# All expert pieces of a layer on VectorE, with a new order of the work

## The diff under test

GROWN, `grow`, `weigh_grown` and the buffer `grown` are gone, so that all twelve pieces take `weigh`, and every `up` waits for the eighth step of `top2`. The offsets of the schedule are other numbers. FILL goes from 0 to 0.55: where the schedule has TensorE idle for over GAP (1.0 us) and a bank is free, 55% of the gap is filled with products of constants whose result nobody reads. The steps of the rotation table now count as using the port that VectorE and GpSimd share in the schedule.

```diff
-GROWN = ((0, 0), (1, 0), (2, 0))
-LOOK = 0.01
-STAGGER = [[-186.01, -389.65, -298.96, -94.68, 232.53, 37.6, -94.98],
+LOOK = 0.02
+STAGGER = [[31.84, -4.67, 27.58, -6.5, 9.03, 5.03, 1.33],
...
-WEIGH_GROWN = gp(1.27) | vec(0.68, True)
...
-                add("up", (n, t, j), pe(0.055 * (last - first)), [("low", n), ("gate", n) if (t, j) in GROWN else ("top2", (n, EARLY))], fills=[("up", n, t, j)])
-                if (t, j) in GROWN:
-                    add("grow", (n, t, j), act(0.6), [("up", (n, t, j))], takes=[("up", n, t, j)])
-                    add("weigh_grown", (n, t, j), WEIGH_GROWN, [("grow", (n, t, j)), ("top2", (n, TOP2_STEPS - 1))])
-                else:
-                    add("weigh", (n, t, j), WEIGH[j], [("up", (n, t, j)), ("top2", (n, TOP2_STEPS - 1))], takes=[("up", n, t, j)])
+                add("up", (n, t, j), pe(0.055 * (last - first)), [("low", n), ("top2", (n, EARLY))], fills=[("up", n, t, j)])
+                add("weigh", (n, t, j), WEIGH[j], [("up", (n, t, j)), ("top2", (n, TOP2_STEPS - 1))], takes=[("up", n, t, j)])
...
-FILL = 0.0
+FILL = 0.55
...
-            todo[me] = ({engine: Cost(us, us + 0.08)}, [("signs",)] * (name == "sign_means"), [("signs",)] * (name == "signs"))
+            todo[me] = ({engine: Cost(us, us + 0.08, name == "table")}, [("signs",)] * (name == "sign_means"), [("signs",)] * (name == "signs"))
...
-        grown = [sb(f"grown{b}", [P, len(GROWN), T]) for b in range(B)]
...
-            def grow(b, arg):
-
-                n, t, j = arg
-                y = read(act, b, "up", n, t, j)
-                release(nc.scalar.activation(grown[b][:, GROWN.index((t, j)), :], y[:], ACT.Relu), b, "up", n, t, j)
...
-            def weigh_grown(b, arg):
-                n, t, j = arg
-                taken(pool, b, "up", n, t, j)
-                taken(pool, b, "logits", n)
-                h, g, weights = weigh_views(b, arg)
-                nc.gpsimd.tensor_tensor(h, g, weights, ALU.mult).then_inc(done["weigh_grown"][POOL][b], 1)
```

More of the change, by code:

```diff
@@ L55 @@
 EARLY = 7
-GROWN = ((0, 0), (1, 0), (2, 0))
 LEVELS = 9
 HOP = {"tensor": 0.11, "scalar": 0.035, "vector": 0.035, "pool": 0.07, "sync": 0.1}
-LOOK = 0.01
-STAGGER = [[-186.01, -389.65, -298.96, -94.68, 232.53, 37.6, -94.98],
[L62 to L104, removed]
[3 rows of a table removed]
[L108 to L127, removed]
-        3): (78.64, 106.7, 90.89, 96.76), ("table", 4): (-183.73, -163.86, -157.56, -127.85), ("table", 5):
-        (40.96, -6.85, -8.02, 37.3), ("table", 6): (277.87, 265.67, 253.79, 259.67)}
@@ new lines @@
+LOOK = 0.02
+STAGGER = [[31.84, -4.67, 27.58, -6.5, 9.03, 5.03, 1.33],
+           [20.84, 11.08, 9.32, 6.5, 27.48, 21.25, 13.9],
+           [-2.28, -11.98, -15.41, -18.61, -12.28, 10.8, 14.31],
+           [27.07, 39.31, 11.89, 10.98, 13.5, 15.3, 10.32]]
+BOOST = {"stats": -7.42, "moments": 16.35, "root": 41.92, "turn": -0.23, "evacuate": 0.37, "ffn": -8.85, "residual":
+         -0.24, "normalise": 1.22, "ssm_in": 9.7, "ssm_rotate": 23.8, "ssm_sum": -15.23, "ssm_scan": -3.31,
+         "ssm_back": -29.25, "ssm_out": -3.66, "shared_up": 18.06, "shared_relu": 3.26, "shared_square": 39.34,
+         "gate": 10.41, "gate_exp": 6.94, "top2": 7.92, "low": 7.27, "up": -3.88, "weigh": 22.95, "hidden_turn":
+         -7.62, "square": -1.29, "down": -15.24, "residual_half": -4.22, "query": -16.38, "query_below": 8.63,
+         "query_exp": 36.9, "query_phi": -1.14, "key_value": 7.45, "key_below": -0.9, "key_exp": 4.41,
+         "key_phi": 8.59, "sums": 11.15, "head_mask": -18.8, "apply": 34.12, "den": -30.9, "den_inverse": 18.2,
+         "divide": -6.01, "o_turn": -6.71, "o_evacuate": -20.18, "wo": 24.91, "store": 4.7, "sign_means":
+         -54.34, "signs": 16.97, "constants": -13.95, "table_base": -20.61, "table_bound": -40.36, "table_root":
+         45.89, "table_first": -6.25, "table": 16.07, "up_weights": -5.61, "shared_weights": 26.88,
+         "down_weights": -13.87, "warm": 4.69}
@@ new lines @@
+FINE = {("stats", 0): (-48.58, -38.81, -35.05, -47.03), ("stats", 1): (-1.65, 7.17, 17.69, 8.91), ("stats", 2): (1.89,
+        2.7, 19.23, 3.59), ("stats", 3): (1.89, 10.12, 34.12, 12.73), ("stats", 4): (3.2, -12.02, -7.77,
+        -16.11), ("stats", 5): (-2.29, -9.86, 1.91, 0.14), ("moments", 0): (-5.19, -15.54, -42.45, -32.44),
+        ("moments", 1): (-11.82, -21.17, -23.61, -18.78), ("moments", 2): (-51.87, -44.15, -41.07, -67.39),
+        ("moments", 3): (15.19, 8.71, 8.49, 10.03), ("moments", 4): (-19.06, -25.13, -26.49, -20.9), ("moments",
+        5): (8.68, 2.64, 6.65, 12.95), ("root", 0): (-5.9, 8.92, 12.34, 6.87), ("root", 1): (-11.28, -20.89,
+        -1.76, -13.56), ("root", 2): (0.7, 0.09, -0.61, -4.81), ("root", 3): (13.35, -21.01, -1.64, 7.78),
+        ("root", 4): (-42.99, -41.6, -37.43, -40.95), ("root", 5): (-9.57, -4.24, 15.1, -15.75), ("turn", 0):
+        (-20.69, -23.27, 3.55, -14.74), ("turn", 1): (-5.26, 16.98, -0.04, 0.01), ("turn", 2): (6.11, 7.97,
+        32.03, 17.61), ("turn", 3): (2.02, 3.9, -14.68, 3.34), ("turn", 4): (-9.02, -1.82, -2.51, -0.88),
+        ("turn", 5): (18.0, 25.83, 21.64, 18.85), ("evacuate", 0): (-2.63, -20.05, -11.69, -1.05), ("evacuate",
+        1): (-28.29, -27.11, -31.88, -23.48), ("evacuate", 2): (27.3, -1.04, 16.89, 21.17), ("evacuate", 3):
+        (-21.6, -34.62, -32.92, -37.42), ("evacuate", 4): (-7.64, 4.94, -11.84, -3.26), ("evacuate", 5):
+        (-44.41, -50.9, -47.09, -48.75), ("ffn", 0): (41.54, 58.19, 41.64, 57.51), ("ffn", 2): (-21.95, -5.2,
+        -3.11, 0.53), ("residual", 0): (28.26, -4.33, 25.56, 1.5), ("residual", 1): (1.09, -17.95, -30.53,
+        0.37), ("residual", 2): (0.83, -11.19, -14.0, -12.34), ("residual", 4): (2.3, 1.0, 6.11, 5.34),
+        ("normalise", 1): (-1.64, -14.54, -0.79, -6.92), ("normalise", 3): (-21.76, -20.1, -13.52, -10.91),
+        ("normalise", 4): (28.37, 25.96, 14.64, 20.04), ("normalise", 5): (-40.87, -50.36, -27.77, -40.14),
+        ("ssm_in", 1): (22.78, 16.89, -7.69, 8.55), ("ssm_rotate", 1): (-1.92, 13.73, 9.71, -2.31), ("ssm_sum",
+        1): (0.66, -2.23, 37.68, 21.32), ("ssm_scan", 1): (12.59, -6.15, 21.47, 14.69), ("ssm_back", 1): (-29.8,
+        -17.46, -18.34, -29.93), ("ssm_out", 1): (-13.67, -9.73, -12.93, -16.31), ("shared_up", 3): (-4.86,
+        2.42, -13.56, 2.69), ("shared_up", 5): (15.11, 13.7, -3.84, 24.47), ("shared_relu", 3): (-35.46, -17.44,
+        -25.38, -11.27), ("shared_relu", 5): (-4.72, -23.56, -16.42, -30.66), ("shared_square", 3): (-21.58,
+        -25.46, -38.12, -39.04), ("shared_square", 5): (16.52, 6.4, 25.46, 31.17), ("gate", 3): (12.1, -10.01,
+        9.28, 9.03), ("gate", 5): (-2.87, -7.94, -6.79, -10.97), ("gate_exp", 3): (-6.83, -16.14, -13.73,
+        -15.85), ("gate_exp", 5): (-1.99, -0.38, 0.35, 1.39), ("top2", 3): (-11.38, -20.4, -21.7, -11.51),
+        ("top2", 5): (61.75, 70.21, 46.24, 29.2), ("low", 3): (24.23, 41.97, 28.97, 17.62), ("low", 5): (-28.73,
+        -19.77, -5.13, -0.36), ("up", 3): (-5.69, -7.91, -6.43, -5.5), ("up", 5): (-13.68, -6.04, -11.46,
+        -13.64), ("weigh", 3): (-4.04, 13.34, -0.2, -3.54), ("weigh", 5): (24.17, 23.16, 27.35, 32.04),
+        ("hidden_turn", 3): (27.29, 26.02, 30.41, 24.51), ("hidden_turn", 5): (6.67, 2.5, 10.07, 6.8),
+        ("square", 3): (3.3, 0.3, 17.54, 0.48), ("square", 5): (-48.96, -53.46, -46.57, -50.08), ("down", 3):
+        (-5.28, -5.99, -23.64, -5.0), ("down", 5): (-37.72, -35.75, -24.33, -28.72), ("residual_half", 3):
+        (20.91, -0.49, 27.75, -3.34), ("residual_half", 5): (20.19, -2.05, -6.86, -0.91), ("query", 4): (0.15,
+        -3.6, -5.23, 11.79), ("query_below", 4): (-35.82, 15.21, -3.34, -16.61), ("query_exp", 4): (48.5, 58.74,
+        51.09, 49.71), ("query_phi", 4): (-1.87, 13.37, 10.63, 5.51), ("key_value", 4): (3.77, 14.61, 16.72,
+        13.25), ("key_below", 4): (25.15, 25.74, 27.43, 46.54), ("key_exp", 4): (-13.71, -12.02, -15.2, -25.51),
+        ("key_phi", 4): (33.99, 49.22, 34.65, 39.52), ("sums", 4): (1.04, 23.17, 3.73, -3.68), ("head_mask", 4):
+        (10.74, 14.15, -4.42, 11.75), ("apply", 4): (-8.71, -14.2, 0.22, -6.74), ("den", 4): (-7.97, -9.28,
+        -0.35, -10.45), ("den_inverse", 4): (-20.3, -4.9, -2.67, -19.29), ("divide", 4): (-13.61, -17.99,
+        -15.57, -12.34), ("o_turn", 4): (1.69, 5.81, -2.7, -10.28), ("o_evacuate", 4): (-12.05, -13.11, -2.65,
+        -10.88), ("wo", 4): (-23.74, -28.65, -20.8, -26.94), ("store", 6): (6.74, 39.43, 13.01, 53.28),
+        ("table_base", 0): (10.45, -7.58, 0.46, -17.7), ("table_bound", 0): (6.32, 11.5, -4.04, 5.68),
+        ("table_root", 0): (-0.39, 22.12, 25.46, 13.9), ("table_first", 0): (18.27, -2.92, 20.54, -2.12),
+        ("table", 0): (-15.68, -25.41, -23.06, -15.81), ("table", 1): (5.7, -14.43, 9.45, -12.42), ("table", 2):
+        (31.54, 37.69, 26.16, 35.38), ("table", 3): (-2.14, 4.37, 4.85, -4.1), ("table", 4): (9.36, -8.92,
```

(33 more changed lines are left out.)

## The program it belongs to

```python
x = x + 0.5 * sign_ffn(layernorm(x))      # layer 0
x = x + ssm(layernorm(x))                 # layer 1
x = x + 0.5 * sign_ffn(layernorm(x))      # layer 2
x = x + 0.5 * moe(layernorm(x))           # layer 3
x = x + linear_attention(layernorm(x))    # layer 4
x = x + 0.5 * moe(layernorm(x))           # layer 5

def moe(x):
    scores = sigmoid(x @ gate_w.T)
    _, sel = top_k(scores + expert_bias, 2)
    routed_in = x[token] * scores[token, sel]           # score weighs the input
    h = square(relu(bf16(routed_in @ w_up[expert].T)))  # 176 hidden values for each expert
    routed_out = h @ w_down[expert].T
    hs = square(relu(x @ shared_w_up.T))
    return sum_of_two(routed_out) + hs @ shared_w_down.T
```

## The kernel as it stood

| what | value |
|---|---|
| time, median of 3 runs | 175.52 us (175.26 to 175.6) |
| the profiled execution | 175.71 us, its span 173.8 us |
| busy TensorE / VectorE / ScalarE / GpSimd | 157.7 / 141.8 / 115.4 / 92.0 us |
| share of the span | 91% / 82% / 66% / 53% |
| mean granted TensorE clock | 0.979 of full speed |
| granted clock, slices 4 to 6 of 40 (13.0 to 26.1 us), in tenths | 8, 5, 8 |
| chain that ended last, by engine | PE 69%, DVE 13%, POOL 7%, issue 5%, ACT 4% |

### Its profile

How to read it: one execution, slowest core, us unless ns; L and a number is a source line. 1 busy time by engine, 2 the same in 40 slices (tenths; PEclk the granted TensorE clock), 3 DMA queues, 4 the chain that set the end, 5 groups by cost and what they waited for, 6 DMA issues and landing times.

```text
span 173.8 us, 4258 instructions
## 1 busy us (share of the span) xinstructions
PE 157.7 (91%) x1425; PEld 121.6 (70%) x1425; DVE 141.8 (82%) x534; ACT 115.4 (66%) x220; POOL 92.0 (53%) x165
## 2 busy tenths in 40 slices
PE   6872878598999979999999999999999999999992
PEld 1771635485397767867688887778877887868891
DVE  0899989999898999965699993599848996868770
ACT  3757150356695379899979695577796588488181
POOL 2342467875802637760860398637843855852600
PEclk9998589999999999999999999999999999999999
DMA  5980000000000000000000000000000000200012
GB/s 152 331 330 2 0 0 4 0 0 2 0 2 4 2 4 0 2 4 0 0 4 0 4 0 4 2 0 0 4 2 0 13 23 4 60 30 4 16 48 62
DMA packets 5317, 4.86 MB, mean 28 GB/s; under 512 B 432, under 2 KB 4784, under 8 KB 5296
## 3 DMA queue, kind: packets, MB, share of 16 engines
q1 hardware_dynamic: 5152, 4.37, 7.6%
q10 hardware_dynamic: 144, 0.22, 0.4%
HBM read 3.54 MB, written 1.05 MB: 26 GB/s over the span
## 4 chain that ended last, share of the span: by engine, by line
PE 69%; DVE 13%; POOL 7%; issue 5%; ACT 4%; DVEq 0%; POOLq 0%
PE bank L769 9%; PE bank L742 9%; PE bank L722 9%; PE bank L641 5%; PE bank L688 4%; PE bank L707 4%; PE bank L788 4%; PE bank L754 4%; PE bank L675 3%; DVE stats L1155 3%; PE bank L760 3%; PE bank L811 2%; PE bank L711 2%; PE bank L826 2%; PE bank L798 2%
## 5 line engine op out<-in xcount | busy, mean ns | idle before, releaser
L1274 DVE SCALAR_TENSOR_TENSOR work<-bank,picked 128x512 bf16<-128x512 f32 (+1 forms) x72 | 42.4, 624 | 3.3 <-PE bank L722 3.0
L934 ACT ACTIVATE work<-bank 128x1024 bf16<-128x1024 bf16 x32 | 32.5, 1030 | 11.2 <-PE bank L742 11.2
L1035 POOL TENSOR_TENSOR work<-grown,picked 128x512 bf16<-128x512 f32 x24 | 24.5, 1040 | 19.3 <-ACT grown L927 10.7
L742 PE MATMUL bank<-ident_b,work 128*128 128x128 bf16 x352 | 26.4, 219 | 1.0 <-DVE work L1274 1.0
L742 PEld LDWEIGHTS bank<-ident_b,work 128*128 128x128 bf16 x352 | 21.6, 98 | 6.6 <-DVE work L1274 2.4
L722 PE MATMUL bank<-up_w,xl 128*128 128x512 bf16 (+1 forms) x96 | 26.1, 362 | 0.0
L1155 DVE BATCH_NORM_STATS2 stats<-x 128x6 f32<-128x128 f32 x96 | 22.0, 281 | 4.7 <-DMA x<-in_u 4.5
L1007 POOL TENSOR_SCALAR rstd<-moments 128x4 f32<-128x4 f32 x24 | 6.2, 260 | 35.7 <-DVE moments L1160 35.2
L769 PE MATMUL bank<-down_w,work 128*128 128x128 bf16 x352 | 24.2, 219 | 0.5 <-ACT work L934 0.5
L896 ACT ACTIVATE xn<-x,rstd 128x128 f32<-128x128 f32 x34 | 14.4, 488 | 15.2 <-POOL rstd L1016 15.1
L769 PEld LDWEIGHTS bank<-down_w,work 128*128 128x128 bf16 x352 | 21.6, 98 | 3.3 <-ACT work L934 0.7
(11 more groups left out here) (125 smaller groups left out, 313.7 us busy)
## 6 DMA issues: line engine op xcount, KB each, us to landing
x<-in_u SPq DMA_DIRECT2D x4, 256.0 KB, 4.4
out<-x SPq DMA_DIRECT2D x8, 128.0 KB, 1.8
pack_up<-in_up SPq DMA_DIRECT2D x1, 704.0 KB, 6.8
pack_down<-in_down SPq DMA_DIRECT2D x1, 704.0 KB, 8.1
pack_ssm<-in_ssm SPq DMA_DIRECT2D x1, 320.0 KB, 5.3
pack_attention<-in_attention SPq DMA_DIRECT2D x1, 256.0 KB, 8.1
pack_moe<-in_moe SPq DMA_DIRECT2D x1, 229.0 KB, 6.9
pack_first<-in_first ACTq DMA_DIRECT2D x1, 216.0 KB, 3.4
```

What stands on the lines that cost most here:

```text
L742: last = nc.tensor.transpose(y[:, P * k:P * (k + 1)], hid[b][:, t, P * u:P * (u + 1)], ident_b[:])
L934: ins = nc.scalar.activation(hidT[b][:, g, 0:E, :], y.rearrange("p (u c) -> p u c", u=E), ACT.Square)
L1035: nc.gpsimd.tensor_tensor(h, g, weights, ALU.mult).then_inc(done["weigh_grown"][POOL][b], 1)
L1274: release(nc.vector.scalar_tensor_tensor(out=h, in0=u, scalar=0.0, in1=weights, op0=ALU.max, op1=ALU.mult), b, "up", n, t, j)
```

## Expected

TensorE was taken to bound the kernel where the change acts. The sum 175.5 + 2 + 1.5 - 1.5 gave 177.5 us, taken as 177.0 us for better placing in the first 60 us; range 171.8 to 182.5 us.

## On the chip

The kernel now needs 4.0% more time.

| | before | after |
|---|---|---|
| time, median | 175.56 us (4 runs, 175.26 to 176.18) | 182.63 us (4 runs, 182.26 to 183.19) |
| ratio | | 1.0402, 95% interval 1.0379 to 1.0425 |
| profiled execution, its span | 175.71, 173.8 us | 183.19, 181.0 us |
| busy TensorE / VectorE / ScalarE / GpSimd | 157.7 / 141.8 / 115.4 / 92.0 us | 163.6 / 153.3 / 103.7 / 76.6 us |
| products that only fill gaps | 7 | 35 |

The kernel is 7.1 us slower. Of the 35 filling products the trace holds 34. The lower half of the table was read from VectorE's residual instructions, matched with the order in which the kernel issues them: on the mean of the streams, 4.8 us are lost by the end of the SSM layer, which the last stream leaves at 60.4 us, before the changed kernel's first expert product, whose weights TensorE loads at 60.9 us.

What follows compares the result with a forecast made beforehand.

Steps and rivals of the forecast that it cites:

- TensorE bounds the kernel, and what delays it is paid: Where the change acts, TensorE is busy for 20.00 us of 80 to 100 us; VectorE is the next fullest engine.
- VectorE rises by 24 pieces of 0.685 us to about 158 us: VectorE gains 24 whole pieces, 16.4 us, rising from 141.8 to about 158 us, as much as TensorE's 157.7 us.
- That load costs 2 us by overflow in the first expert layer and 1.5 us by small gaps: Between 50 and 100 us, 8.2 us of pieces overflow VectorE's 6.5 us free; second expert layer: TensorE gaps of 1 to 2 us.
- Filling keeps the clock up and wins back 1.5 us: Products in early gaps keep TensorE's clock up for ssm_in and neighbouring products; half the possible gain counted, 1.5 us.
- The new order can place work better in the first 60 us, 0.5 us less: Better placing of work in the first 60 us lowers the forecast from 177.5 to 177.0 us.
- The way to a faster kernel, 173.0 us: Filling wins back the whole clock dip, 2.5 us; VectorE's added work fits its 32 us idle; chance of faster 0.38.

## Afterwards

### Why the prediction was right in its direction and short in size

The forecast was 177.0 us, slower, with a range of 171.8 to 182.5 us. Measured were 182.63 us, 7.1 us slower than the kernel before (175.56 us) and outside the range. The main cause, as far as the runs separate it, is the new order of the work, not VectorE's load. With the three pieces back on ScalarE and GpSimd in the new order the kernel still took 181.8 us, 6.2 us more than before. With the old offsets put back for layers 0 to 2 (and in part another order behind them) the changed kernel took 180.1 us, 2.6 us less; with the added pieces then cut to 8 of 512 columns it took 178.8 us, another 1.3 us less; the last 3.3 us stay with the order of the expert and attention layers and with what the expert products wait for. The order is not bad by itself: with all pieces moved to VectorE in the old order the kernel took 185.5 us, so for these pieces the new order wins 2.9 us. It is slower only than the old order with the pieces that the old order was made for.

That the direction came out right was partly luck. The forecast of a slower kernel rested on 3.5 us for VectorE's load, against 2.0 us of gain from filling and from the order. The load measured 0.9 to 1.3 us and the filling nothing; most of the loss lies in the order, which the forecast had counted as a gain.

- **TensorE bounds the kernel, and what delays it is paid: right.** At 60 us TensorE has 114.9 instead of 109.4 us of work left, and is 95 to 96% busy from there to the end in both kernels. That backlog is 5.6 of the 7.2 us by which the span, 181.0 us, is longer.
- **VectorE rises by 24 pieces of 0.685 us to about 158 us: nearly.** It rose from 141.8 to 153.3 us. The pieces took 0.682 us each; four rotations (0.676 us each) and two sums (0.758 us each) of the SSM layer, 4.2 us, went over to GpSimd.
- **That load costs 2 us by overflow in the first expert layer and 1.5 us by small gaps: mis-sized.** With the pieces cut to 8 of 512 columns and every order kept, the changed kernel fell by 0.9 us, to 181.7 us, and with the old early order by 1.3 us. Putting the pieces back on ScalarE and GpSimd in the new order gave 0.8 us. The 2 us were 8.2 us of pieces against 6.5 us of free VectorE time in the old order's stretches, which makes 1.7 and not "at least 2"; in the new order the streams reach the expert layer late, and VectorE is only 15.9 of 20 us busy from 40 to 60 us. From 60 to 100 us it is busy for 39.1 of 40 us, and even so the pieces' time is worth no more than that.
- **Filling keeps the clock up and wins back 1.5 us: wrong.** The filling products ended at 17.9 us and the next real product began at 22.6 us. In the profiled execution TensorE's clock fell to its lower level, 1.2 GHz, at 20.1 us for 10.2 us, where it had been at 16.3 us for 6.8 us before the change; the other three executions had a mean granted clock of 0.979 to 0.981, like the profiled one before (0.979). Without filling the time was the same, 182.7 us; filled to 21.7 us the clock held at 2.4 GHz and the time was 182.0 us. The old dip had little to win back. In the kernel before the first rotation could not start before the rotation table was ready at 22.1 us, and over 34 of its executions those with a mean granted clock of 0.971 had a median of 175.9 us, those with 0.990 one of 175.5 us. By the Trainium skill ("TensorE: Matmul & The Clock Gate", section "Why this matters for your kernels") idle gaps between bursts of products lower the clock. Most traces agree: the dip came in a gap of 4.7 us, and with filling to 21.7 us no gap over 1.1 us was left in that stretch and no dip came. One does not: filled to 22.8 us, with no gap over 1.1 us in that stretch either, the clock fell at 25.3 us for 3.4 us.
- **The new order can place work better in the first 60 us, 0.5 us less: wrong, and the step that failed most clearly.** The SSM layer ended on average at 49.1 instead of 44.3 us. The first stream's statistics for this layer were done at 18.8 instead of 12.3 us, between the steps of the rotation table, so that its first rotation started at 26.6 instead of 22.2 us; what that alone costs was not tried. And GpSimd got all eight rotations back instead of four, and three sums instead of one, in one queue with the roots: it is busy for 18.88 instead of 9.75 us of 40 to 60 us, and the chain of waits stays on it from 37 to 59.7 us. With these eight rotations cut to 8 columns (and the gaps filled further, for the clock) the time fell by 1.8 us; the kernel before, with its four cut, gained nothing (176.8 us, 175.8 us beside it). Counted as 0.5 us of gain, the order of layers 0 to 2 was worth about 2.6 us of loss.
- **The way to a faster kernel, 173.0 us, with the added work in VectorE's idle time at no cost and 2.5 us won from the clock:** its half on VectorE was nearly true (0.9 us), its half on the clock was not.
- **What was left out:** a grown piece did more than spare VectorE. Its product by the up weights could run before the choice of experts was done, and ScalarE could free the bank without waiting for that choice. The weights of the first expert product were loaded at 48.6 us before and are loaded at 60.9 us now, and at 57.8 us with the old order in layers 0 to 2. Moved to VectorE in the old order, with these products put off as the change has it, the pieces cost 9.9 us (185.5 us): about half as work that TensorE still has at 60 us (114.1 instead of 109.4 us), half as idle time behind it (9.4 instead of 4.4 us). How much of this is the later start, the later release of the banks or VectorE's added time was not measured.

What stays open: of the last 3.3 us, how much a better order for the new pieces could win back, and how much the later start of the expert products costs by itself. The two were not tried apart. The new mark on the steps of the rotation table, by which the schedule counts them as using the shared port, is part of the new order and was not tried alone either.

### What to carry to other kernels

Where one engine is full from some point to the end, ask first how much of its work is done by that point; a later order, however well it packs, can hardly make up a backlog. When a step is moved off two half-idle engines, price also what its early start and its quick release of a buffer did, not only the duration. And when an order is made anew together with a change, read the stretch before the change as well: here about 2.6 of the 7.1 us came from layers whose arithmetic the change didn't touch. An order and the work that it was made for are priced together: the same pieces cost 9.9 us in one order and 0.8 us in the other.

### What the runs showed of the hardware

Small GpSimd operations on SBUF can take as long as VectorE's instruction beside them. From the timeline after:

```profile
30.40 0.23 POOL L985 TENSOR_SCALAR rstd<-moments 128x4 f32<-128x4 f32 x1
...
35.85 1.11 POOL L990 TENSOR_SCALAR rstd<-moments 128x4 f32<-128x4 f32 x1
...
41.89 1.20 POOL L985 TENSOR_SCALAR rstd<-moments 128x4 f32<-128x4 f32 x1
...
51.08 2.07 POOL L988 TENSOR_TENSOR rstd<-rstd,neg_half 128x4 f32<-128x4 f32 x1
```

An operation on 128x4 took 0.23 us at 30.4 us and 1.20 us at 41.9 us, where VectorE's scan of 128x512 ran from 41.83 us for 1.22 us; a root took 2.07 instead of 1.04 us beside another scan, from 51.12 us for 1.21 us. By the Trainium skill ("SBUF — State Buffer", section "SBUF: two separate sides") VectorE's instructions with two SBUF inputs and GpSimd's hold one shared pair of ports as an exclusive lock, and the loser waits for the whole instruction. The trace agrees, and shows the lock at work against an operation of four columns, even where GpSimd's record starts 0.04 us before the scan's (51.08 us). The kernel's own schedule gives the roots no share in that port, so it doesn't see these waits. Over 1.04 us for a root and 0.23 us for the steps around it they come to an estimated 3.3 us in the first 60 us, 1.7 us in the kernel before.

The dip of TensorE's clock varied between executions of nearly one order: at 0.55 filling it lasted 10.24 us in one profiled execution and 6.83 us in the one with the old pieces, whose order up to there is the same. It varied between executions of one kernel too: of 34 executions of the kernel before, 8 had a mean granted clock of 0.971, 20 had 0.977 to 0.980, and 6 had 0.990. And it came once where the gaps had been filled, in the execution with the short rotations and FILL = 0.9:

```profile
22.50:25.00 2.50, 0.93 (x6) 0.42 (x4) 2.49 (x16) 1.69 (x5) 0.86 (x2) 1.00 0.00 0
25.00:27.50 2.50, 2.25 (x3) 1.13 (x4) 1.65 (x9) 0.25 (x2) 2.17 (x6) 0.56 0.00 0
```
